# A four-layer graph network on one core: layer 2's sums and folds spread over its z tiles, layer 3's scaled masks made in layer 0

## The chip, the core and the metric

One core of one Trainium2 chip. The metric is the device time of one execution in microseconds (us), the median of several runs. The engines of the core work through programs of their own and wait for each other on semaphores: TensorE (PE; its weight loads are listed apart as PEld), VectorE (DVE), ScalarE (ACT), GpSimd (POOL) and SyncE (SP).

## What is computed

Four layers on one graph of 6250 nodes with 256 features and 106250 edges (padded to 49 x 17 tiles of 128), sorted by destination. Ahead of each layer h = relu(layernorm(x)), behind it x = x + layer(h). Cut to what matters here:

```
layer 0:  nb = segment_sum(edge_weight * h[src], dst)
          out = leaky(h @ W1.T + b1 + (nb + nb * h) @ W2.T + b2);  out / |out|
layer 1:  relu(h @ W1.T + segment_sum((h @ W2.T)[src], dst))
layer 2:  e = (relu(raw @ W_e1.T + b_e1) @ W_e2.T + b_e2) * gate;  e = e @ W_le.T + b_le
          aggr = segment_sum(relu(h[src] + e), dst)
          relu(layernorm((h + aggr) @ W_g1.T + b_g1)) @ W_g2.T + b_g2
layer 3:  tpw = mlp(edge_rbf)                       # 4 weights for each edge and channel
          x0, x1 = up(h)[src]
          m0 = tpw0 * x0 * sh0 + tpw3 * (x1 . sh1) / sqrt(3)
          m1 = tpw1 * x0 * sh1 + tpw2 * x1 * sh0
          A = segment_sum([m0, m1], dst) @ W_lin;  B = polynomial(A)
          o = B @ WB + h @ Wsc;  a norm over all nodes from mean(o0), var(o0), mean(|o1|^2)
```

## The kernel before, in words

**Passes, groups, windows.** Every layer runs 49 passes (`it`) over 17 edge tiles, in six groups k = 0 to 5 of 3, 3, 3, 3, 3 and 2 tiles (`GROUPS`). The destinations of a group lie in a window of 32 nodes. So a segment sum is a matmul with a mask: `ve_hot` (L1034) makes `hot[edge, 32]` by comparing the edge's place in the window with 0 to 31. In layer 0 a second product with the edge weight `ew` follows (L1041), in layer 3 a product with the four `sh` values of the edge into `hot4` (L1047). `pe_sum` (L622; L626 and L631 in layer 3) multiplies masks with gathered rows (layers 0 and 1), messages (layer 2) or products u (layer 3). The tiles of a group land side by side in PSUM. ACT copies them out (`act_parts`, L1463), `pe_fold` (L643) adds the tiles with a matmul by `stacked`, and DVE adds the result into `acc` (`ve_add`, L1060). The fold has one PSUM buffer: the fold of a group waits until the add of the group before has ended.

**Gathers.** POOL fetches one tile of rows per indirect DMA (L552), 17 in a pass. The rows of a group may be overwritten once its sum in the pass before is done, so POOL can be up to six groups ahead.

**Order of the work.** Each engine's order is written out by hand in `pe_edges`, `ve_edges` and `act_edges`. Node work of the pass before (the matmuls with the weights, layer norm, the table of the next layer) is mixed in at numbered positions: `node(2k)` and `node(2k+1)` in group k; positions from 12 on fall into the next pass (`PE_PARTS`, `ve_parts`, `ACT_PARTS`).

**Layers 0 and 1** also do work for later layers. An MLP on `rbf` (L668, ACT L1445 and L1447) gives r for layer 3. The z products of one group for layer 2 are made early: `pe_early_a` (L713) in group 3, `pe_early_z` in group 5, into PSUM banks `EARLY_BANK`; `ve_early_out` (L1083) copies the three z tiles out in group 0 of the next pass, behind three masks and `load_starts`, which loads the window starts into registers. The first MLP matmul of a pass waits for all three copies, as they share banks. `pe_keep_warm` (L855) issues matmuls whose result nobody reads, 4 a group in layer 0 and 2 in layer 1.

In DVE's program the beginning of a pass of layer 0 reads: masks of groups 0 and 1, mask of group 2, `load_starts`, `ve_early_out`, node work (`ve_norm`, L1209 to L1162), `ve_add` of group 4 of the pass before.

**Layer 2** makes z for the four other groups itself (`KEPT`): `pe_a` (L679), ACT relu twice, DVE's low part (L1068), `pe_z` (seven matmuls for each tile, L684 to L688). DVE adds z and the rows (L1105), ACT takes the relu (L1506). Groups 1 and 4 read the stored z. PE sums one group behind and folds two groups behind, at the same place in each group.

**Layer 3** makes tpw (`pe_tpw`, L732 and L733) and DVE the products u (L1121 to L1123). `node_sums` (L1244, L1246) adds up o and its square over the blocks for the norm. At the end `pe_final` adds both over the partitions.

The lines of PE's program in layers 2 and 3, in each group:

```
if l == 2 and k in KEPT:
    pe_a(pe, *next_kept(i, k))
    pe_z(pe, i, k)
...
if l >= 2:
    pe_fold_behind(pe, it, k, 2, first)
node(2 * k)
...
elif k:
    pe_sum(pe, l, it, k - 1, 0, 1)
```

Of the kernel before, what the change touches and what calls it, by code (L numbers as in the profile page):

```python
# [16 lines left out]
P = 128  # L17
# [19 lines left out]
EARLY_BANK = (3, 2, 0)  # L37
# [30 lines left out]
def build(nc, io, n_nodes, n_edges):  # L68
# [7 lines left out]
    with ExitStack() as ctx:  # L76
# [19 lines left out]
        zg_dram = nc.dram_tensor("zg", [NI, len(EARLY), P, 3 * D], F32, kind="Internal").ap()  # L96
        r3_dram = nc.dram_tensor("r3", [NI, 2, 2, C, MB * MW], F32, kind="Internal").ap()
# [24 lines left out]
        o_sum, o_sq = m_sums[:, 0:D], m_sums[:, D:2 * D]  # L122
# [18 lines left out]
        hot4 = arena[:, RING * 3 * 8 * C:RING * 3 * (8 * C + 4 * WIN)].rearrange("p (t k w) -> p t k w", t=RING * 3, k=4)  # L141
        rbf = arena[0:32, 0:MB * MW]
# [98 lines left out]
        zg_out = sem("zg_out")  # L241
        zg_in = [sem(f"zg_in{j}") for j in range(len(EARLY))]
# [54 lines left out]
        o_sqd = sem("o_sqd")  # L297
# [89 lines left out]
        def sp_sh(sp, half, i, it, nw):  # L387


            t0, n, groups = HALVES[half]  # L390
            if it is not None:
                sp.wait_ge(hot_ready, (it * NG + groups[-1] + 1) * nw)
# [3 lines left out]
        def sp_edges(sp, l, it, i, more):  # L396
# [28 lines left out]
        def sp_edges_3(sp, it, i, nw, left):  # L425

            if left:
                sp_indices(sp, 1, i + 1, it + 1)  # L430
                sp_r3(sp, i + 1, 0)
                sp_sh(sp, 0, i + 1, it, nw)
# [4 lines left out]
            if left:  # L437
                sp_sh(sp, 1, i + 1, it, nw)
# [54 lines left out]
        def sp_layer_3(sp, nw):  # L493
            a, z = layer_its[3]
            for half in range(2):
                sp_indices(sp, half, 0, a)
                sp_sh(sp, half, 0, None, nw)
# [8 lines left out]
        def sp_layer(sp, l, nw):  # L506
# [11 lines left out]
            for half in range(2):  # L518
                sp_indices(sp, half, 0, a if l else None)
            with sp.Fori(a, z - 1) as it:  # L520
                sp_edges(sp, l, it, it - a, True)
            sp_edges(sp, l, z - 1, z - 1 - a, False)
# [80 lines left out]
        def pe_sum(pe, l, it, k, w, nw):  # L603
# [9 lines left out]
            pe.wait_ge(hot_ready, (it * NG + k) * nw + (w + 1))  # L613
# [41 lines left out]
        def pe_mlp(pe, l, i, stage, m):  # L655
# [35 lines left out]
        def pe_z(pe, i, k):  # L691
# [4 lines left out]
            for t in range(GROUPS[k][1]):  # L696
# [103 lines left out]
        def pe_edges(pe, l, it, nw, node, first):  # L800
# [17 lines left out]
            if l == 2 and first:  # L818
                pe_a(pe, i, 0)
            for k in range(NG):  # L820
# [6 lines left out]
                if l == 2 and k in KEPT:  # L827
                    pe_a(pe, *next_kept(i, k))
                    pe_z(pe, i, k)
# [4 lines left out]
                if l >= 2:  # L834
# [14 lines left out]

        def pe_keep_warm(pe, n, it):  # L850

            pe.wait_ge(early_z_read, it * 3 + 1)
# [55 lines left out]
        def pe_final(pe):  # L908

            pe.wait_ge(o_summed, 2 * NB + 2)  # L910
            pe.matmul(ps_edge[:, 0, 0:D], ones[:, :], o_sum[:, :], start=True, stop=True)
            pe.matmul(ps_edge[:, 1, 0:D], ones[:, :], o_sq[:, :], start=True, stop=True).then_inc(f_mm, 1)
# [102 lines left out]
        def ve_hot(ve, l, it, k, w, nw):  # L1015
# [22 lines left out]
            part = q * nw + (w + 1)  # L1038
            if l == 0:
# [199 lines left out]
        def ve_node_sums(ve, l, b):  # L1239
# [3 lines left out]
            ve.wait_ge(o_summed, (b + 1) * 2)  # L1243
# [64 lines left out]
        def ve_edges(ve, l, it, nw, node, first):  # L1308
# [648 lines left out]
```

## Time and profile before

| | us |
|---|---|
| median of 3 runs | 5018.05 |
| lowest, highest | 5012.48, 5030.12 |
| the profiled execution | 5020.83 |
| its span, first to last instruction | 5018.9 |

| engine | busy, us | share of the span |
|---|---|---|
| PE | 4344.3 | 87% |
| POOL | 3257.3 | 65% |
| PEld | 2832.2 | 56% |
| DVE | 2796.3 | 56% |
| ACT | 2167.4 | 43% |

The mean granted clock of PE is 0.88 of 2.4 GHz. The busy share is an average over four layers with different work, so each layer is to be read by itself. "Idle before" names who released an engine from its wait, and "issue" is idle time in which the engine waited for nothing that the profile shows, its own sequencer's work (register loads) among it. Busy times of PE come from modelled ends of pipelined matmuls.

### The profile page before, as it was taken

The numbers are of one execution on the slowest core, as the hardware profiler recorded it, in microseconds if no ns is written. First come the engines' busy times: TensorE is split into PE (matmuls) and PEld (weight loads), VectorE is DVE, ScalarE is ACT, GpSimd is POOL, SyncE is SP. The second block draws the span as 40 slices with busy tenths as digits, with TensorE's granted clock in tenths as the row PEclk, the third lists the DMA queues.
The fourth block names the chain that finished last, engine by engine and source line by source line (L and its number), as shares of the span: only waits on it lengthen the run. The fifth ranks groups of instructions, "written<-read, shape, count | busy, mean of one in ns | idle before, by whom it ended". The sixth has DMA issues, their size and how long they took to land.

```text
span 5018.9 us, 116603 instructions
## 1 busy us (share of the span) xinstructions
PE 4344.3 (87%) x29767; PEld 2832.2 (56%) x29963; DVE 2796.3 (56%) x7953; ACT 2167.4 (43%) x4605; POOL 3257.3 (65%) x3346
## 2 busy tenths in 40 slices
PE   2899999999899999998899999899978888888883
PEld 1455555555455555554666666666656666666662
DVE  5344444444333333333566666666657888888886
ACT  2455555555345555554555555555541111111110
POOL 0777777776677777775666565666637677677761
PEclk7888898888889899888999999999988888888886
DMA  5555555555466666665555555555535555555552
GB/s 192 153 163 159 155 163 157 164 155 161 142 186 190 186 192 192 187 189 172 155 150 151 152 152 152 151 149 152 152 105 154 154 152 147 150 151 152 147 151 76
DMA packets 498849, 791.98 MB, mean 158 GB/s; under 512 B 157173, under 2 KB 366454, under 8 KB 498678
## 3 DMA queue, kind: packets, MB, share of 16 engines
q0 software_dynamic: 159936, 436.95, 30.9%
q1 hardware_dynamic: 199094, 181.07, 12.3%
q10 hardware_dynamic: 139776, 173.47, 10.6%
q8 instruction: 18, 0.29, 0.0%
q14 instruction: 25, 0.20, 0.0%
HBM read 636.96 MB, written 154.14 MB: 158 GB/s over the span
## 4 chain that ended last, share of the span: by engine, by line
PE 61%; DVE 12%; issue 11%; DVEq 6%; DMA 3%; POOL 3%; ACT 3%; SPq 0%; ACTq 0%; POOLq 0%
PE ps_fold L643 9%; PE ps_sum L622 8%; PE ps_edge L668 7%; PE ps_edge L855 6%; PE ps_node L568 4%; PE ps_node L569 4%; PE ps_edge L679 3%; POOL rows L552 3%; PE ps_sum L631 2%; PE ps_edge L684 2%; PE ps_edge L688 2%; PE ps_edge L687 2%; PE ps_edge L686 2%; DVEq L1305 2%; PE ps_sum L626 2%
## 5 line engine op out<-in xcount | busy, mean ns | idle before, releaser
L552 POOL DMA_INDIRECT rows<-table,idx x3332 | 3254.9, 977 | 1577.3 <-issue 1009.2
L1463 ACT COPY parts<-ps_sum 96x256 f32<-96x256 f32 (+1 forms) x1176 | 429.6, 365 | 1680.1 <-PE ps_sum L631 982.1
L643 PEld LDWEIGHTS ps_fold<-stacked,parts 96*128 96x128 f32 (+1 forms) x4704 | 671.1, 205 | 580.1 <-issue 354.9
L643 PE MATMUL ps_fold<-stacked,parts 96*128 96x32 f32 (+1 forms) x4704 | 754.9, 285 | 235.6 <-DVE acc L1060 210.6
L1060 DVE TENSOR_TENSOR acc<-acc,ps_fold 128x64 f32 x1176 | 258.0, 219 | 732.3 <-PE ps_fold L643 642.2
L622 PE MATMUL ps_sum<-rows,hot 128*32 128x256 f32 x4998 | 617.2, 431 | 21.7 <-DMA rows<-table,idx 20.0
L668 PE MATMUL ps_edge<-arena,m_sums 128*128 128x384 f32 (+1 forms) x882 | 440.9, 615 | 112.1 <-DVE zg_stage L1083 86.7
L1105 DVE SCALAR_TENSOR_TENSOR rows<-ps_edge,ew,rows 128x256 f32<-128x256 f32 x539 | 260.8, 484 | 345.0 <-PE ps_edge L688 290.4
L855 PE MATMUL ps_edge<-zeros,ident 128*128 128x512 bf16 x1274 | 404.7, 423 | 19.0 <-issue 11.2
L1506 ACT ACTIVATE rows<-rows 128x768 f32<-128x768 f32 (+1 forms) x294 | 237.7, 809 | 326.6 <-DVE rows L1105 323.3
L622 PEld LDWEIGHTS ps_sum<-rows,hot 128*32 128x32 f32 x4998 | 137.7, 113 | 352.7 <-issue 309.8
L1034 DVE TENSOR_TENSOR hot<-iota,rel 128x96 f32<-128x96 f32 (+1 forms) x1176 | 288.7, 251 | 59.1 <-issue 37.6
L732 PE MATMUL ps_edge<-m_hi,r_sb 128*128 128x256 f32 x833 | 269.1, 348 | 51.2 <-DVE arena L1123 46.5
L1447 ACT ACTIVATE arena<-ps_edge 128x384 f32<-128x384 f32 x441 | 216.7, 492 | 222.5 <-PE ps_edge L668 217.3
L687 PE MATMUL ps_edge<-wc_lo,split 128*128 128x256 f32 x1078 | 303.2, 281 | 0.0
L688 PE MATMUL ps_edge<-wc_hi,split 128*128 128x256 f32 x1078 | 303.1, 281 | 0.0
L686 PE MATMUL ps_edge<-wc_hi,split 128*128 128x256 f32 x1078 | 302.5, 281 | 0.0
L631 PE MATMUL ps_sum<-arena 128*32 128x128 f32 x4998 | 288.8, 308 | 0.0
L684 PE MATMUL ps_edge<-bc,ones 128*128 128x256 f32 x833 | 278.6, 334 | 5.2
L855 PEld LDWEIGHTS ps_edge<-zeros,ident 128*128 128x128 bf16 x1470 | 140.2, 106 | 251.5 <-issue 178.2
L1467 ACT ACTIVATE split<-ps_edge,be 128x384 fp32r<-128x384 f32 (+1 forms) x394 | 219.0, 556 | 135.0 <-PE ps_edge L679 115.7
L668 PEld LDWEIGHTS ps_edge<-arena,m_sums 128*128 128x128 f32 (+1 forms) x882 | 168.1, 220 | 182.2 <-DVE zg_stage L1083 98.6
(199 smaller groups left out, 7831.6 us busy)
## 6 DMA issues: line engine op xcount, KB each, us to landing
r<-arena ACTq DMA_DIRECT2D x294, 192.0 KB
r_sb<-r SPq DMA_DIRECT2D x294, 192.0 KB
rows<-table,idx POOLq DMA_INDIRECT x3332
zg<-zg_stage ACTq DMA_DIRECT2D x98, 384.0 KB
early_sb<-zg SPq DMA_DIRECT2D x98, 384.0 KB
arena<-in_raw SPq DMA_DIRECT2D x296, 96.0 KB
h_t_in<-h_t ACTq DMA_DIRECT2D x196, 128.0 KB
early_sb<-in_raw SPq DMA_DIRECT2D x196, 96.0 KB
```

The lines of the kernel that those rows point to most:

```text
L552: pool.indirect_dma_start(rows[:, t, :], None, table[l], bass.IndirectOffsetOnAxis(ap=idx[:, t:t + 1], axis=0)).then_inc(rows_in[k], 16)
L622: mm = pe.matmul(part(j), hot[:, t0 + j, :], rows[:, t0 + j, :], start=True, stop=True, skip_group_check=True)
L631: mm = pe.matmul(out, hot4[:, q, 1 + x, :], u_ring[:, q, 4 + x:8:3 - x, :], start=False, stop=(x == 2), skip_group_check=True)
L643: mm = pe.matmul(ps_acc[:, c, :], parts[0:n * WIN, k % 2, c * P:(c + 1) * P], stacked[0:n * WIN, :], start=True, stop=True, skip_group_che ...
L668: pe.matmul(ps_edge[:, m % 2, 0:MW], w[:, :], src, start=True, stop=True).then_inc(mlp_mm[stage], 1)
L684: pe.matmul(z, rounded(ones[:, :]), rounded(bc3[:, :]), start=True, stop=False)
L686: pe.matmul(z, rounded(hi[:, c, :]), rounded(wc_hi[:, c, :]), start=False, stop=False)
L687: pe.matmul(z, rounded(hi[:, c, :]), rounded(wc_lo[:, c, :]), start=False, stop=False)
L688: mm = pe.matmul(z, rounded(lo[:, c, :]), rounded(wc_hi[:, c, :]), start=False, stop=(c == 1))
L855: pe.matmul(ps_edge[:, 3, :], ident[:, 0:P // 2].bitcast(BF16), zeros[:, :, :].rearrange("p c n -> p (c n)").bitcast(BF16), start=True, st ...
L1034: ve.tensor_tensor(hot[:, t0:t0 + n, :], iota[:, :].unsqueeze(1).broadcast_to([P, n, WIN]), where.unsqueeze(2).broadcast_to([P, n, WIN]), ...
L1463: act.copy(parts[0:n * WIN, k % 2, :], ps_parts[0:n * WIN, :]).then_inc(parts_out, 1)
```

## The change

1. Layer 0 makes `mask x sh` for layer 3: DVE multiplies the plain mask by `sh` into `hot4_stage` (a ring of three groups), ACT stores it in `hot4_dram`, and layer 3 loads it back through ACT's queue, two groups ahead. `ve_hot` is no longer called in layer 3. The loads of `sh` on SP move from layer 3 to layer 0.
2. `ve_early_out` moves from group 0 of the next pass to the end of group 5 of its own pass (layers 0 and 1). The banks change, and the first MLP matmul waits for the first copy alone.
3. In layer 2 PE's order is written out anew (`pe_edges_2`): no fold or sum stands in groups 1 and 4, they stand between and behind the z tiles of the other groups. The calls of `act_parts` and `ve_add` are moved to match.
4. In layer 3 ACT writes o0 and the square of o1 into one tile, and there is one running sum instead of two.

```diff
 EARLY_A, EARLY_LO, EARLY_Z = 3, 4, 5
-EARLY_BANK = (3, 2, 0)
+ADDED_LATE = ((-2,), (), (-1,), (1,), (), (3,))
+EARLY_BANK = (0, 3, 2)
...
+        hot4_dram = nc.dram_tensor("hot4", [NI + 1, NG, P, 3 * 4 * WIN], F32, kind="Internal").ap()
...
+        hot4_stage = arena[:, 11 * MW:14 * MW].rearrange("p (t k w) -> p t k w", t=RING * 3, k=4)
...
 # sp_edges
             if more:
                 for half in range(2):
                     sp_indices(sp, half, i + 1, it + 1)
+                if l == 0 and nw == 1:
+                    for half in range(2):
+                        sp_sh(sp, half, i + 1, lambda k: (hot4_made, i * NG + k))
...
 # pe_sum
-            pe.wait_ge(hot_ready, (it * NG + k) * nw + (w + 1))
+            if l == 3 and nw == 1:
+                pe.wait_ge(hot4_in[k % RING], (it - a) * 32 + (k // RING) * 16 + 16)
+            else:
+                pe.wait_ge(hot_ready, (it * NG + k) * nw + (w + 1))
...
 # pe_mlp, stage 0
-                pe.wait_ge(early_z_read, (layer_its[l][0] + i) * 3 + 3)
+                pe.wait_ge(early_z_read, (layer_its[l][0] + i) * 3 + 1)
...
+        def pe_edges_2(pe, it, node, first):
+            i = it - layer_its[2][0]
+            if first:
+                pe_a(pe, i, 0)
+            pe_a(pe, i, 2)
+            pe_z(pe, i, 0)
+            if not first:
+                pe_fold(pe, it - 1, 4, 0, 1)
+            node(0)
+            if not first:
+                pe_sum(pe, 2, it - 1, 5, 0, 1)
+            node(1)
+            node(2)
+            node(3)
+            pe_a(pe, i, 3)
+            pe_z(pe, i, 2, (0, 1))
+            pe_sum(pe, 2, it, 0, 0, 1)
+            pe_z(pe, i, 2, (2,))
+            if not first:
+                pe_fold(pe, it - 1, 5, 0, 1)
+            node(4)
+            pe_sum(pe, 2, it, 1, 0, 1)
+            node(5)
+            pe_a(pe, i, 5)
+            pe_z(pe, i, 3)
+            pe_fold(pe, it, 0, 0, 1)
+            node(6)
+            pe_sum(pe, 2, it, 2, 0, 1)
+            pe_fold(pe, it, 1, 0, 1)
+            node(7)
+            node(8)
+            node(9)
+            pe_a(pe, i + 1, 0)
+            pe_z(pe, i, 5, (0,))
+            pe_sum(pe, 2, it, 3, 0, 1)
+            pe_z(pe, i, 5, (1,))
+            pe_fold(pe, it, 2, 0, 1)
+            node(10)
+            pe_sum(pe, 2, it, 4, 0, 1)
+            pe_fold(pe, it, 3, 0, 1)
+            node(11)
...
 # pe_keep_warm
-            pe.wait_ge(early_z_read, it * 3 + 1)
+            pe.wait_ge(early_z_read, it * 3 + 2)
...
 # ve_hot, behind the mask
+            if l == 0 and nw == 1:
+                slot = ring_of(k)
+                ve.wait_ge(hot_part, part)
+                ve.wait_ge(sh_in[k // 3], i * 16 + 16)
+                ve.wait_ge(hot4_out[k % RING], (i * 2 + k // RING) * 16 + 16)
+                pass_waits(ve)
+                ve.tensor_tensor(hot4_stage[:, slot:slot + n, :, :], hot[:, t0:t0 + n, :].unsqueeze(2).broadcast_to([P, n, 4, WIN]),
+                                 sh[:, t0:t0 + n, :].unsqueeze(3).broadcast_to([P, n, 4, WIN]), ALU.mult).then_inc(hot4_made, 1)
+                ve.wait_ge(hot4_made, i * NG + k + 1)
             if l == 0:
                 ve.wait_ge(hot_part, part)
                 ve.tensor_tensor(hot[:, t0:t0 + n, :], hot[:, t0:t0 + n, :],
...
 # ve_node_sums
             ve.tensor_tensor(o_sum[0:m, :], o_sum[0:m, :], t_out[0:m, :], ALU.add).then_inc(o_summed, 1)
-            ve.wait_ge(o_sqd, b + 1)
-            ve.tensor_tensor(o_sq[0:m, :], o_sq[0:m, :], h_new[0:m, :], ALU.add).then_inc(o_summed, 1)
...
 # ve_edges
                 if l == 2:
                     ve_msg(ve, i, it, k)
+                    if k == 3:
+                        ve_add(ve, l, it, 0, 0, 1, starts[2])
+                    if k == 5:
+                        ve_add(ve, l, it, 2, 0, 1, starts[4])
...
-                if l < 2 and k == 0 and not first:
-                    ve_early_out(ve, it - 1)
                 if l == 3:
-                    if k == 0:
-                        ve_hot(ve, l, it, 0, 0, 1)
                     ve_u(ve, i, it, k, 1)
                 node(2 * k)
-                if l == 3 and k + 1 < NG:
-                    ve_hot(ve, l, it, k + 1, 0, 1)
                 if k == 0 and l == 3:
                     starts = load_starts(ve, i, NG)
-                if k >= LAG or not first:
+                if l == 2:
+                    for g in ADDED_LATE[k]:
+                        if g >= 0 or not first:
+                            ve_add(ve, l, it, g, 0, 1, starts[g + LAG])
+                elif k >= LAG or not first:
                     ve_add(ve, l, it, k - LAG, 0, 1, starts[k])
                 node(2 * k + 1)
+                if l < 2 and k == EARLY_Z:
+                    ve_early_out(ve, it)
...
 # act_edges, layer 2
+                    if k == 2:
+                        act_parts(act, it, 0, 0, 1)
+                    if k == 5:
+                        act_parts(act, it, 3, 0, 1)
                     node(2 * k)
                     act_relu_msg(act, i, k)
-                    act_parts_behind(act, it, k, first)
+                    if k == 0 and not first:
+                        act_parts(act, it - 1, 5, 0, 1)
+                    if k in (2, 3, 5):
+                        act_parts(act, it, k - 1, 0, 1)
...
 # act_edges, layer 3
                     act_parts_behind(act, it, k, first)
+                    if k or not first:
+                        act_hot4_in(act, *((i, k + 2) if k + 2 < NG else (i + 1, k + 2 - NG)))
...
 # act_edges, layers 0 and 1
+                    if l == 0 and k == 0:
+                        act_hot4_out(act, i, 0)
+                    if l == 0 and k + 1 < NG:
+                        act_hot4_out(act, i, k + 1)
```

## Rows read from the trace of the kernel before

**Rows 1.** Busy time by engine in a stretch of each layer: busy us (instructions), PEclk, DMA share, GB/s.

```profile
250.00:1250.00 1000.00, 929.42 (x5077) 512.13 (x5164) 424.54 (x1476) 553.92 (x1043) 718.55 (x739) 0.89 0.55 159
1350.00:2350.00 1000.00, 956.05 (x5199) 552.79 (x5290) 362.28 (x1197) 519.20 (x1058) 759.95 (x780) 0.90 0.64 189
2500.00:3700.00 1200.00, 1085.13 (x7336) 755.31 (x7334) 767.98 (x2066) 702.88 (x1495) 725.30 (x748) 0.94 0.52 152
3900.00:4900.00 1000.00, 854.49 (x8698) 671.06 (x8699) 822.13 (x2135) 158.03 (x500) 703.01 (x712) 0.87 0.52 150
```

**Rows 2.** Lines once per pass, layers 0, 2, 3: ns min/median/max, first to last start (us).

```profile
L1213 DVE SCALAR_TENSOR_TENSOR x_all<-y,small,x_all x49: 483/485/486, 179.9 to 1276.2; 128x256 f32 x47, 128x256 f32<-128x256 f32 x2
...
L1235 DVE TENSOR_TENSOR x_all<-x_all,y x49: 424/426/427, 2442.7 to 3743.8; 128x256 f32 x47, 128x256 f32<-128x256 f32 x2
...
L1289 DVE TENSOR_TENSOR y<-rowc,h_new_t x49: 210/217/219, 3810.1 to 4943.1; 128x64 f32<-128x64 f32 x49
```

**Rows 3.** POOL's waits in layer 1 (1350 to 2350): us in total, times, longest us.

```profile
POOL rows L552 <- issue: 223.1, 732, 0.3
...
POOL rows L552 <- PE ps_sum L622: 6.1, 20, 0.3
```

**Rows 4.** DVE at a seam of layer 0, timeline: start us, us, line, [idle before <- releaser].

```profile
711.55 0.26 DVE L1034 TENSOR_TENSOR hot<-iota,rel 128x96 f32<-128x96 f32 x1 [0.29 <-issue]
711.94 0.26 DVE L1041 TENSOR_TENSOR hot<-hot,ew 128x96 f32<-128x96 f32 x1
...
713.14 0.26 DVE L1041 TENSOR_TENSOR hot<-hot,ew 128x96 f32<-128x96 f32 x1
714.85 1.09 DVE L1083 COPY zg_stage<-ps_edge 128x256 f32<-128x256 f32 x3 [1.45 <-issue]
715.86 0.14 DVE L1209 TENSOR_SCALAR small<-small 128x1 f32<-128x1 f32 x1
...
717.87 0.22 DVE L1060 TENSOR_TENSOR acc<-acc,ps_fold 128x64 f32 x1
```

**Rows 5.** PE in layer 0, timeline: the same seam, and ahead and behind one fold in two passes running.

```profile
703.47 0.63 PE L643 MATMUL ps_fold<-stacked,parts 96*128 96x32 f32 x4
...
713.38 0.63 PE L622 MATMUL ps_sum<-rows,hot 128*32 128x256 f32 x4
...
716.00 0.91 PE L668 MATMUL ps_edge<-arena,m_sums 32*128 32x384 f32 x2 [1.43 <-DVE zg_stage L1083]
...
718.37 0.63 PE L643 MATMUL ps_fold<-stacked,parts 64*128 64x32 f32 x4
...
724.12 0.63 PE L643 MATMUL ps_fold<-stacked,parts 96*128 96x32 f32 x4
```

**Rows 6.** Busy time, granted clock (third from the right) in slow stretches of layers 0 and 3.

```profile
759.20:769.60 10.40, 10.18 (x33) 4.63 (x28) 2.69 (x12) 5.18 (x10) 7.82 (x9) 0.51 0.56 165
...
4312.40:4319.60 7.20, 6.63 (x45) 5.36 (x45) 6.59 (x15) 0.64 (x2) 5.50 (x6) 0.53 0.48 138
```

**Rows 7.** Groups by line and form, layer 3: count | busy us, mean ns | idle before.

```profile
L1047 DVE TENSOR_TENSOR arena<-hot,sh 128x384 f32<-128x384 f32 x210 | 117.2, 558 | 8.3
...
L1034 DVE TENSOR_TENSOR hot<-iota,rel 128x96 f32<-128x96 f32 x209 | 53.0, 253 | 13.1 <-PE ps_sum L631 13.1
```

**Rows 8.** PE's waits in layer 3 (3900 to 4900): us in total, times, longest us.

```profile
PE ps_fold L643 <- DVE acc L1060: 80.5, 42, 2.0
PE ps_edge L732 <- DVE arena L1123: 33.8, 42, 1.1
```

**Rows 9.** DVE at a seam of layer 3, timeline: the add of group 4's fold.

```profile
4309.67 0.22 DVE L1060 TENSOR_TENSOR acc<-acc,ps_fold 128x64 f32 x1 [0.97 <-issue]
```

**Rows 10.** PE's waits in layer 2 (2500 to 3700): us in total, times, longest us.

```profile
PE ps_fold L643 <- DVE acc L1060: 108.1, 88, 1.3
```

**Rows 11.** ACT and PE in group 1 of a pass of layer 2, timeline.

```profile
3014.45 0.38 ACT L1532 ACTIVATE y_t<-ps_tp 128x256 f32<-128x256 f32 x1
...
3015.22 0.60 PE L643 MATMUL ps_fold<-stacked,parts 64*128 64x32 f32 x4 [1.27 <-DVE acc L1060]
```

More of the change, by code:

```diff
@@ L241, in build @@
         zg_out = sem("zg_out")
+        hot4_made = sem("hot4_made")
+        hot4_out = [sem(f"hot4_out{j}") for j in range(RING)]
+        hot4_in = [sem(f"hot4_in{j}") for j in range(RING)]
         zg_in = [sem(f"zg_in{j}") for j in range(len(EARLY))]
@@ L296, in build @@
         o_copied = sem("o_copied")
-        o_sqd = sem("o_sqd")
         o_kept = sem("o_kept")
@@ L385, in sp_indices, with sp_sh, sp_edges @@
             sp.dma_start(idx[:, t0:t0 + n], io["src"][:, bass.ds(i * TPI + t0, n)]).then_inc(idx_in[half], 16)
-        def sp_sh(sp, half, i, it, nw):
+        def sp_sh(sp, half, i, used):
             t0, n, groups = HALVES[half]
-            if it is not None:
-                sp.wait_ge(hot_ready, (it * NG + groups[-1] + 1) * nw)
+            if used is not None:
+                sp.wait_ge(*used(groups[-1] + 1))
                 pass_waits(sp)
             sp.dma_start(sh[:, t0:t0 + n, :], io["sh"][:, bass.ds(i * TPI + t0, n), :]).then_inc(sh_in[half], 16)
-        def sp_edges(sp, l, it, i, more):
+        def sp_edges(sp, l, it, i, nw, more):
             for m in MLP_IN[l]:
@@ L425, in sp_edges_3, with used @@
         def sp_edges_3(sp, it, i, nw, left):
+            def used(k):
+                return hot_ready, (it * NG + k) * nw
             if left:
@@ L431, in sp_edges_3 @@
                 sp_r3(sp, i + 1, 0)
-                sp_sh(sp, 0, i + 1, it, nw)
+                if nw > 1:
+                    sp_sh(sp, 0, i + 1, used)
                 sp_r3(sp, i + 1, 1)
@@ L436, in sp_edges_3 @@
                 sp_indices(sp, 0, i + 2, it + 2)
-            if left:
-                sp_sh(sp, 1, i + 1, it, nw)
+            if left and nw > 1:
+                sp_sh(sp, 1, i + 1, used)
         def sp_raw(sp, i, groups):
@@ L496, in sp_layer_3 @@
                 sp_indices(sp, half, 0, a)
-                sp_sh(sp, half, 0, None, nw)
+                if nw > 1:
+                    sp_sh(sp, half, 0, None)
             sp.wait_ge(zg_read, NI * 2 + 2)
@@ L689, in z_products, with pe_z @@
             return mm
-        def pe_z(pe, i, k):
+        def pe_z(pe, i, k, tiles=None):
             j = KEPT.index(k)
             pe.wait_ge(r_lo_done, i * NZ + j + 1 + 2)
-            for t in range(GROUPS[k][1]):
+            for t in tiles or range(GROUPS[k][1]):
                 q = KEPT_FROM[j] + t
@@ L817, in pe_edges @@
                 return
-            if l == 2 and first:
-                pe_a(pe, i, 0)
+            if l == 2:
+                pe_edges_2(pe, it, node, first)
+                return
             for k in range(NG):
@@ L1604, in act_close @@
                 act_zg_out(act, l, layer_its[l][1] - 1)
+            if l == 0:
+                for k in range(2):
+                    act.dma_start(hot4_dram[NI, k, :, :], hot4_stage[:, ring_of(k):ring_of(k) + 3, :, :].rearrange("p t k w -> p (t k w)")).then_inc(hot4_out[k], 16)
             if l >= 2:
@@ L1659, in act_layer @@
                     act.wait_ge(s_pstore_t[half], stored(half))
+            if l == 1 and nw == 1:
+                for j in range(RING):
+                    act.wait_ge(hot4_out[j], (NI * 2 + (j < 2)) * 16 + 16)
             if l == 2:
@@ L1666, in act_layer @@
                 act.wait_ge(table_out, 16 * 3 * NB + 16)
+            if l == 3 and nw == 1:
+                act.wait_ge(z_done, NI * ZT + ZT)
+                act.wait_ge(r_lo_done, NI * NZ + 1 + 2)
+                for k in range(RING):
+                    act_hot4_in(act, 0, k)
             run_layer(act, l, nw, act_edges, ACT_PARTS[l], act_close)
@@ L1846, in program @@
                     act_layer(act, l, nw)
+                if nw == 1:
+                    for j in range(2):
+                        act.wait_ge(hot4_in[j], (NI * 2 + 1) * 16)
             branch(act, program)
```

46 lines of the change are left out of this document (26 added, 20 removed).

## The prediction, made blind

> **What bounds the kernel now.** The four layers run one after the other, 49 passes of 17 tiles each, so I cut the trace by layer. First the busy times by stretch [rows 1]: in layers 0 to 2 TensorE (PE) is busy for 90% and more, in layer 3 for 85%, with the granted clock at 0.89, 0.90, 0.94 and 0.87. Then the first and last start of a line that runs once per pass [rows 2]: (1276.2 - 179.9)/48 = 22.84 us a pass in layer 0, 27.11 in layer 2 and 23.60 in layer 3. With 21.8 for layer 1 (below), 49 passes of each are 4672 us; the rest is setup, closings and the end.
>
> The gathers on POOL are a floor. In layer 1 POOL starts 780 gathers in 1000 us [rows 1], and hardly any of its idle time is a wait for PE: 6 us against 223 us of issue [rows 3]. So a gather takes 1.28 us and a pass 17 x 1.28 = 21.8 us. Layer 1 is POOL-bound; layer 3 can't go far below that.
>
> Layers 0, 2 and 3 are bound by PE's own stream and short waits in it. At the seam of two passes of layer 0 the timeline of VectorE (DVE) [rows 4] and of PE [rows 5] must be read side by side. DVE makes three masks of the new pass (711.55 to 713.40; .60 us from one to the next), loads the window starts into registers (the 1.45 us of "issue" ahead of 714.85), copies three z tiles out of PSUM, finishes node work from 715.86, and at 717.87 adds the fold of group 4 of the pass before. PE waits 1.43 us at 716.00 for those copies, and at 718.37 starts the next fold (group 5), which may start only when that add has ended, at 718.09. That chain of DVE is hidden by 0.28 us.
>
> Such a wait has a second price. At 759.2 us PE's clock falls to its lower level (1.2 of 2.4 GHz; a mean of 0.51 over 10.4 us [rows 6]), behind a wait of the same kind. A mean of 0.89 says that 22% of layer 0, 5.0 us of a pass, runs at half rate. Layer 3 has a 7.2 us stretch [rows 6]; 0.87 is 26% of 23.6, 6.1 us, about one such stretch in each pass.
>
> **Part 1: layer 0 makes the products mask x sh.** Six more DVE products a pass, stored by ACT. Duration from layer 3, same shapes: 0.558 us [rows 7]. The old multiply by ew starts 0.39 us behind the mask, as it waits for it [rows 4]; the product now stands between, and the multiply waits for it too, so each mask costs 0.56 + 0.12 = 0.68 us more. That is 3.9 us a pass on an engine busy for 42%. But three of the six lie at the seam: +2.0 us.
>
> The early z copies also move from behind the register loads to the end of the pass before. PE no longer waits 1.43 us at its first MLP matmul. But DVE's program is in order: it now stands still until the last z tile is done, about 713.3 (PE's next matmul starts at 713.38), and the masks and loads that ran beside z come after it. The new seam, from z's end Z: copy and branch 0.8, three masks 3 x 1.28 = 3.85, register loads 1.45, node work 2.0, add 0.2, together Z + 8.3. It was Z + 4.8. PE gets to that fold at Z + 3.5, since its wait at 716.00 is gone, and now waits 4.8 us. The fold moves from Z + 5.05 to Z + 8.4: **+3.3 us a pass**. Behind it in PE's queue stand every MLP, sum and node matmul of the pass; ACT's copies and POOL's next gathers wait for those sums. A pass at the full clock takes 724.12 - 703.47 = 20.65 us today [rows 5], so it becomes 24.0.
>
> The clock: today's waits of 1.4 us cost 22.84 - 20.65 = 2.2 us a pass. For a wait of 4.8 us there is no row. Low end 0: 24.0 us, +57 us over the layer. High end: the 10.4 us stretch in each pass, 5.2 us: 29.2, +310 us. I take one 7.2 us stretch per pass as in layer 3, the nearest row with a wait in each pass, less the part that falls into the wait itself (about 1 us): 3.1. Layer 0 goes to 27.0, **+4.2 x 49 = +204 us**. The Trainium skill, "TensorE: Matmul & The Clock Gate", section on HAM oscillation, says that a gap that recurs in each loop pass makes each pass begin again on the slow clock; layer 3's stretch in each pass agrees. If instead only the old mean of 2.2 us held, layer 0 would come to 26.2 us, +165.
>
> Other things of this part are hidden. ACT's six stores a pass stand where it waits for sums. SP's two sh loads wait for products made a good half pass before they are used. The 54.6 MB written here and read in layer 3 add about 49 GB/s to 159, to 208; layer 1 has 189 with share 0.64 and PE is not starved there [rows 1, 3]. If that cover fails, each mask waits for a store of three groups earlier. "DMA: Bandwidth & Descriptors" (the Trainium skill, section on issuing engines) says that all issuers share the same 16 DMA engines, which speaks against the change. I give it no term, but a rival.
>
> **Part 2: layer 3 loses the masks.** Six masks and products go, 5 x 0.81 and a smaller sixth, some 4.6 us a pass [rows 7], and one of two running sums. On the path is only what stands ahead of the fold's add: PE waits there for 1.9 us a pass (80.5/42) and for 0.8 on the u products (33.8/42) [rows 8]. Ahead of the add at 4309.67 stand mask and product of group 1 (0.81 us), then the register loads [rows 9], which stay; with some 0.2 us of group 0 I take 1.0 us. The wait for u follows from that same add and stays. The reads (ACT, three groups ahead, ACT busy for 16%) are early enough. **-1.0 x 49 = -49 us**. Ends: 0 if PE then waits for something else, and -91 us if the slow stretch goes as well (23.6 to POOL's floor, 21.75).
>
> **Part 3: layer 2's new order.** PE loses 108.1/88 = 1.23 us at two folds of each pass [rows 10]. The folds go elsewhere, but the next thing in the queue takes up most of each wait. At 3015.22 it is the second node matmul, which needs ACT's copy of 3014.45 to 3014.83 [rows 11], so it saves 0.3. At group 4 it is the node block: it needs masks, layer norm scale and the add of group 1, now with one more add (0.22 us) ahead, +0.1. So -0.2 us by order, and -0.3 as a chance that the half-rate stretch (6% of clock, up to 1.6 us) becomes rarer: **-25 us**, ends +10 and -80.
>
> **Small.** Layer 1: POOL-bound, its masks are plain (no product, no ew) and the new seam stays covered: -5 (ends 0, -20). The end has one matmul pair and one sum less, -2.
>
> **Sum**: 5020.8 (profiled execution: span 5018.9 and 1.9 around it) + 204 - 5 - 25 - 49 - 2 = 5144; the median of the three runs is 3 us lower: **5141 us**.
>
> **Rivals.**
> 1. The wait comes, but the clock charges nothing new: layer 0 at 24.0 to 25.2, +57 to +115; with the rest, 4995 to 5050. For: much of the slow stretch could fall into the wait. Against: waits of 1.4 us already cost 2.2. Chance 0.15.
> 2. Faster: the clock decides for the change. In layer 3 the stretch after group 1's fold goes and the pass meets POOL's floor (-91); in layer 2 likewise (-80); layer 0 stays at +57 to +115. About 4940. It decides if the remaining waits (2.9 us a pass in layer 3) no longer lower the clock and layer 0 costs under 3.4 us a pass. Against: the two waits in layer 3 stand close together and only one gets shorter. Chance 0.12.
> 3. The traffic counts: PE or DVE wait for rows or for read masks, gathers slow down. 30 to 100 us on top: about 5210. Against: layer 1's row. Chance 0.06.
> 4. It does not do what it says, the seam being covered by something that I read wrongly, all else as forecast: 4940 to 5000. Chance 0.04. What speaks against is the margin of 0.28 us.
> Forecast: 0.63.
>
> **Numbers.** The forecast's own range is 5060 to 5235. I leave out about 0.1 below and 0.08 above: 4990 to 5235. A difference of 0.3% (15 us) is about what a measurement can tell from none. Faster by more (below 5003): rivals 2 and 4 and a little of 1, 0.17; within: 0.06, from rival 1; slower: 0.77.
>
> **What would show it.** Right: PE waits at the fold for DVE's add by 4 to 5 us once in each pass of layer 0; the wait at the first MLP matmul is gone; L1213's line gives 26 to 28 us a pass; a slow stretch follows each wait; layer 3's DVE share falls from 82% to about 66% and its pass to 22.5 or so; POOL waits for sums in layer 0. Wrong: a pass of layer 0 under 24 us, a fold there that starts within 6 us of the last z tile, or layer 3 at 21.8 with the clock near 1.

## The result and the profile after

The changed kernel takes **5217.4 us** (median of 4 runs, 5214.4 to 5218.2); the kernel before took 5018.1 beside it. The ratio is 1.0402, 95% interval 1.0376 to 1.0428: 199 us more, of which the prediction had 123. The profiled execution has a span of 5216.0 us at a mean granted clock of 0.877. Line numbers in each fence are those of its own kernel.

The stretches of the four layers, as in [rows 1]: us, then busy us (instructions) of PE, its weight loads, DVE, ACT and POOL, then PEclk, DMA share, GB/s.

```profile
300.00:1300.00 1000.00, 788.07 (x4372) 438.12 (x4372) 480.26 (x1461) 469.60 (x881) 595.74 (x622) 0.88 0.58 177
1550.00:2550.00 1000.00, 960.20 (x5324) 546.03 (x5323) 376.78 (x1204) 519.07 (x1063) 757.50 (x783) 0.91 0.65 190
2700.00:3900.00 1200.00, 1109.60 (x7330) 775.13 (x7331) 769.20 (x2066) 696.22 (x1495) 757.82 (x747) 0.94 0.52 152
4100.00:5100.00 1000.00, 860.43 (x8704) 678.73 (x8705) 638.47 (x1589) 162.68 (x503) 672.33 (x712) 0.86 0.65 195
```

And the lines that run once per pass, as in [rows 2]:

```profile
L1288 DVE SCALAR_TENSOR_TENSOR x_all<-y,small,x_all x49: 483/485/486, 187.5 to 1480.7; 128x256 f32 x47, 128x256 f32<-128x256 f32 x2
...
L1310 DVE TENSOR_TENSOR x_all<-x_all,y x49: 425/426/427, 2640.8 to 3941.3; 128x256 f32 x47, 128x256 f32<-128x256 f32 x2
...
L1362 DVE TENSOR_TENSOR y<-rowc,h_new_t x49: 214/219/221, 4008.8 to 5139.4; 128x64 f32<-128x64 f32 x49
```

Over 48 intervals a pass of layer 0 takes 26.94 us (22.84 before), of layer 2 27.09 (27.11), of layer 3 23.55 (23.60). Layer 0 holds the whole difference: 4.10 x 49 = 201 us. In layer 3 DVE's share fell from 82% to 64% and the pass did not get shorter.

One seam of layer 0, DVE's timeline, to be laid beside [rows 4]. The last z tile ends at about 646.2 us.

```profile
646.39 0.42 DVE L1158 COPY zg_stage<-ps_edge 128x256 f32<-128x256 f32 x1 [0.40 <-PE ps_edge L706]
647.03 0.26 DVE L1099 TENSOR_TENSOR hot<-iota,rel 128x96 f32<-128x96 f32 x1 [0.21 <-PE ps_sum L640]
647.65 0.56 DVE L1111 TENSOR_TENSOR arena<-hot,sh 128x384 f32<-128x384 f32 x1 [0.36 <-DVE hot L1099]
648.33 0.26 DVE L1116 TENSOR_TENSOR hot<-hot,ew 128x96 f32<-128x96 f32 x1
...
651.04 0.26 DVE L1116 TENSOR_TENSOR hot<-hot,ew 128x96 f32<-128x96 f32 x1
652.43 0.15 DVE L1284 TENSOR_SCALAR small<-small 128x1 f32<-128x1 f32 x1 [1.13 <-issue]
...
654.47 0.22 DVE L1135 TENSOR_TENSOR acc<-acc,ps_fold 128x64 f32 x1
```

PE at the same seam, to be laid beside [rows 5]:

```profile
646.17 0.62 PE L640 MATMUL ps_sum<-rows,hot 128*32 128x256 f32 x4
...
647.28 0.91 PE L686 MATMUL ps_edge<-arena,m_sums 32*128 32x384 f32 x2
...
649.09 0.63 PE L640 MATMUL ps_sum<-rows,hot 128*32 128x256 f32 x6
654.74 1.06 PE L661 MATMUL ps_fold<-stacked,parts 64*128 64x32 f32 x4 [5.02 <-DVE acc L1135]
655.73 1.65 PE L686 MATMUL ps_edge<-arena,m_sums 128*128 128x384 f32 x2
...
660.11 0.89 PE L686 MATMUL ps_edge<-arena,m_sums 128*128 128x384 f32 x2
```

Three times mask, product and multiply (647.03 to 651.3), the register loads (1.13 of issue), the node part, the add: PE stands still for 5.02 us, and the first fold starts 8.6 us behind z. The pair of MLP matmuls behind it takes 1.65 us, and the next pair of the same shape, at 660.11, takes 0.89: the first ran at the lower clock. POOL, whose next gathers wait for the sums, waits for them 218.0 us between 300 and 1200 (77.5 before). The windows of a slow stretch in layer 0 and one in layer 3, as in [rows 6]:

```profile
652.40:659.20 6.80, 4.46 (x13) 2.22 (x16) 4.08 (x15) 2.65 (x5) 1.71 (x2) 0.50 0.34 104
4509.20:4516.40 7.20, 6.11 (x41) 4.84 (x42) 5.07 (x10) 1.09 (x3) 4.00 (x6) 0.53 0.63 190
```

PE's waits in layer 0 (300 to 1300 us): us in total, times, longest.

```profile
PE ps_fold L661 <- DVE acc L1135: 185.5, 37, 5.1
PE ps_node L583 <- DVE q_t L1215: 31.4, 36, 1.2
```

PE's waits in layer 3 (4100 to 5100), to [rows 8]; below, those in layer 2 (2700 to 3900), to [rows 10].

```profile
PE ps_fold L661 <- DVE acc L1135: 56.3, 42, 1.3
PE ps_edge L750 <- DVE arena L1198: 47.1, 42, 1.2
```

```profile
PE ps_tp L778 <- ACT h_new L1643: 49.7, 44, 1.1
PE ps_node L583 <- ACT y_t L1620: 40.4, 44, 0.9
```

In layer 3 the wait at the fold fell from 1.92 to 1.34 us a pass, and that for the u products rose from 0.80 to 1.12. In layer 2 the fold waits (2.46 us a pass) are gone, and two others stand in their place, 2.05 us a pass.

### The profile page after: what moved, and what is told of

It reads as the page before. It is cut to its first block, busy times and chain, and to the rows that moved or that the text cites. A ratio compares the mean times of both kernels' runs of the same rounds, so it can differ in the third digit from the quotient of the medians.

```text
span 5216.0 us, 118070 instructions
## 1 busy us (share of the span) xinstructions
PE 4379.4 (84%) x29961; PEld 2857.2 (55%) x29961; DVE 2759.8 (53%) x7610; ACT 2166.1 (42%) x4605; POOL 3241.4 (62%) x3346
## 4 chain that ended last, share of the span: by engine, by line
PE 60%; issue 10%; DMA 9%; DVE 8%; POOL 5%; DVEq 3%; ACT 2%; ACTq 1%; SPq 1%; POOLq 0%
PE ps_fold L661 8%; PE ps_sum L640 6%; PE ps_edge L686 6%; POOL rows L567 5%; PE ps_edge L921 4%; DMA h_t_in<-h_t 4%; PE ps_node L583 4%; PE ps_edge L697 3%; PE ps_edge L705 3%; PE ps_edge L706 3%; PE ps_edge L704 3%; PE ps_edge L702 3%; PE ps_node L584 3%; PE ps_sum L649 3%; PE ps_sum L644 2%
## 5 line engine op out<-in xcount | busy, mean ns | idle before, releaser
L640 PE MATMUL ps_sum<-rows,hot 128*32 128x256 f32 x4998 | 577.8, 405 | 22.0 <-DMA rows<-table,idx 20.6
L921 PE MATMUL ps_edge<-zeros,ident 128*128 128x512 bf16 x1470 | 459.3, 427 | 0.0
L750 PE MATMUL ps_edge<-m_hi,r_sb 128*128 128x256 f32 x833 | 280.5, 359 | 68.6 <-DVE arena L1198 61.9
L649 PE MATMUL ps_sum<-arena 128*32 128x128 f32 x4998 | 277.7, 299 | 0.0
L649 PEld LDWEIGHTS ps_sum<-arena 128*32 128x32 f32 x4998 | 223.3, 122 | 73.9 <-issue 23.6
L750 PEld LDWEIGHTS ps_edge<-m_hi,r_sb 128*128 128x128 f32 x833 | 191.1, 229 | 130.4 <-DVE arena L1198 91.6
```

The lines of the kernel that those rows point to most:

```text
L640: mm = pe.matmul(part(j), hot[:, t0 + j, :], rows[:, t0 + j, :], start=True, stop=True, skip_group_check=True)
L649: mm = pe.matmul(out, hot4[:, q, 1 + x, :], u_ring[:, q, 4 + x:8:3 - x, :], start=False, stop=(x == 2), skip_group_check=True)
L750: pe.matmul(out, both, rounded(m4_hi[:, :]), start=True, stop=False)
L921: pe.matmul(ps_edge[:, 3, :], ident[:, 0:P // 2].bitcast(BF16), zeros[:, :, :].rearrange("p c n -> p (c n)").bitcast(BF16), start=True, st ...
```

## The experiments

Passes are read from the same three once-per-pass lines in every kernel. Ratios are against the kernel before, run beside each.

**1. The early copies put back in the changed kernel.**

```
-EARLY_BANK = (0, 3, 2)
+EARLY_BANK = (3, 2, 0)
...
+                if l < 2 and k == 0 and not first:
+                    ve_early_out(ve, it - 1)
...
-                if l < 2 and k == EARLY_Z:
-                    ve_early_out(ve, it)
```

> The changed kernel with the early copies of layers 0 and 1 put back where they were (in group 0 of the next pass, behind the masks of groups 0 to 2, banks 3, 2, 0, the MLP's first stage waiting for all three). Seam theory (VectorE's chain between the last z tile and the first fold is what layer 0 pays for): the masks no longer start behind the copies but up to 2 us before them, so the fold that starts 8.6 us after z in the changed kernel starts 7 us after it, the pass falls from 26.9 to 25 us (24.5 to 26), the kernel to 5125 us (5100 to 5175). Layers 1 to 3 keep 21.6, 27.1 and 23.9. Rival A, the queues (the six stores on ScalarE's queue and their traffic set the pass): nothing changes, 26.9 and 5217. Rival B, the copies are all of it and the products are hidden: the pass goes back to 22.9 and the kernel to 5025.

Measured: 5223.7 us, 1.0424 (1.0381 to 1.0467); layer 0 26.98 us. The number is rival A's; its reason, the queues, fell later with runs 3 and 7. The seam theory had expected 25 us and missed. PE's waits in layer 0 (300 to 1300), and two lines of DVE's timeline at a seam:

```profile
PE ps_edge L686 <- DVE zg_stage L1158: 147.0, 37, 4.0
```

```profile
652.10 1.09 DVE L1158 COPY zg_stage<-ps_edge 128x256 f32<-128x256 f32 x3 [1.45 <-issue]
...
657.20 0.56 DVE L1111 TENSOR_TENSOR arena<-hot,sh 128x384 f32<-128x384 f32 x1 [1.69 <-DMA hot<-arena]
```

The wait has moved from the fold to the first MLP matmul and is 4 us long: masks, products and register loads now delay the copies in place of the add. So for the changed kernel the place of the copies is neutral. The second line shows a product that waits for the store of its buffer. PE's waits hold none for a mask, and the pass is no longer than without this wait (26.94), so it is off the path.

**2. The copies moved alone, in the kernel before.**

> The kernel before with the early copies of layers 0 and 1 alone moved to the end of the pass, ahead of the next pass's masks (banks 0, 3, 2, waits to match); no products, no stores, layer 3 and layer 2 as before. Seam theory, by the terms of the prediction: copy 0.8, three masks of 0.6, register loads 1.45, node work 2.0 and the add stand behind the last z tile, so the fold starts 6.3 us behind it in place of 5.05, and with the clock the pass grows from 22.84 to 24.1 (23.7 to 25): kernel 5075 us (5055 to 5120). Rival A, now that putting the copies back in the changed kernel took nothing off (26.98 against 26.94): the place of the copies is neutral, since what they delay in one order they wait for in the other: 22.9 and 5020. Rival B, the wait at the first MLP matmul that goes was what started the slow stretches: under 22.3, 4985.

Measured: 5034.9 us, 1.0055 (1.0033 to 1.0077); layer 0 23.37 us. PE's waits there (300 to 1200):

```profile
PE ps_fold L643 <- DVE acc L1060: 97.4, 39, 2.6
```

+0.53 us a pass, less than half of the expected 1.25 and between the seam theory and rival A. The fold's wait of 2.5 us takes the place of the 1.43 at the MLP. From runs 1 and 2, in us a pass: copies alone +0.53, products alone (with stores) +4.14, both +4.10. The products with their stores are the cost (runs 3 and 7 tell these two apart); the two numbers don't add up, since one chain of waits replaces the other.

**3. The products made, but not stored or read.** Stores, reads and their waits go; layer 3 makes masks and products itself again, from sh loaded once more. Layer 0's products are dropped.

```
-                    if l == 0 and k + 1 < NG:
-                        act_hot4_out(act, i, k + 1)
...
-                    if k or not first:
-                        act_hot4_in(act, *((i, k + 2) if k + 2 < NG else (i + 1, k + 2 - NG)))
```

> The changed kernel with layer 0's products made and then dropped: no stores, no reads, and layer 3 makes masks and products itself as before (sh is loaded in both layers). VectorE's seam in layer 0 is as in the changed kernel, ScalarE's queue is free of the stores. Seam theory: layer 0 stays at 26.9 less the part that ScalarE's queue adds through the late load of h_t (PE waits 0.85 us a pass for q_t, of which the clock's answer is none): 26.1 (25.8 to 26.9). Rival, the traffic or the queue carries most of it: layer 0 under 25 us, and the kernel under 5120. Layer 3 goes back to 23.6 in both, which is no change, since its moved masks gave nothing in the changed kernel; kernel 5177 us (5150 to 5220).

Measured: 5218.6 us, 1.0410 (1.0385 to 1.0434); layer 0 26.94 us, layer 3 23.56. PE's waits in layer 0, and its busy times (both 300 to 1200):

```profile
PE ps_fold L656 <- DVE acc L1129: 160.9, 33, 4.9
```

```profile
300.00:1200.00 900.00, 739.07 (x3925) 404.96 (x3924) 437.31 (x1317) 418.75 (x793) 540.15 (x561) 0.85 0.46 135
```

The same stretch of the changed kernel:

```profile
300.00:1200.00 900.00, 707.43 (x3927) 393.16 (x3926) 433.32 (x1317) 422.49 (x790) 537.64 (x561) 0.88 0.58 176
```

The traffic fell from 176 to 135 GB/s and the pass did not move by 0.01 us. The wait for q_t is gone, yet my 26.1 was wrong: the granted clock fell from 0.88 to 0.85, and PE was busy for 31.6 us more with the same matmuls, 0.95 us a pass, about as much as the wait had cost. Why the clock answers so stays open. The Trainium skill, "DMA: Bandwidth & Descriptors" (section on issuing engines), says that all issuers share the same 16 DMA engines. In this run that sharing shows no cost: the pass is the same with 0.58 and with 0.46 of their time taken.

**4. TensorE kept busy in its waits**, in the changed kernel. The added matmuls write parts of PSUM that nothing else uses at the time.

```
+            for _ in range(n):
+                pe.matmul(out, ident[:, 0:P // 2].bitcast(BF16),
+                          zeros[:, 0, :].bitcast(BF16), start=True, stop=True, skip_group_check=True)
...
                     pe_sum(pe, l, it, k, 0, 1)
+                    if l == 0 and k == 0:
+                        pe_fill(pe, ps_edge[:, 3, 0:D], 40)
                     pe_fold_behind(pe, it, k, 1, first)
```

> The changed kernel with TensorE kept busy in the waits that stand ahead of its slow stretches, nothing else altered: 40 matmuls of 256 columns (4.3 us at 2.4 GHz) between sum(0) and the fold of group 5 in each pass of layer 0, 8 ahead of the second half of the node part and 10 ahead of the transposes in layer 2, 10 ahead of the fold of group 5 and 8 ahead of the third block of products in layer 3. Clock theory (each pass loses what its one slow stretch takes, the wait itself stays): layer 0 loses its 6.8 us stretch at half rate and falls from 26.9 to 24.2 us (23.8 to 25), layer 2 its 3.6 us stretch, 27.1 to 26.0, layer 3 its 7.2 us stretch, 23.9 to 22.4 (21.8 to 23); the kernel to 4965 us (4930 to 5050). Rival A, the clock is a symptom and VectorE's chain sets the pass: the granted clock goes to 1.0 and no pass changes by more than 0.3 us, 5217. Rival B, the added matmuls push the folds back: each pass longer by 0.3 to 1 us, over 5240.

Measured: 4911.8 us, 0.9805 (0.9766 to 0.9845); layer 0 24.50 us, layer 2 25.77, layer 3 21.10. The stretches of layers 0, 2 and 3:

```profile
300.00:1300.00 1000.00, 956.12 (x6334) 601.53 (x6415) 525.54 (x1611) 512.11 (x968) 676.19 (x687) 1.00 0.63 194
...
2700.00:3700.00 1000.00, 996.14 (x7135) 710.14 (x7136) 674.62 (x1813) 606.85 (x1311) 694.16 (x656) 1.00 0.53 160
3900.00:4700.00 800.00, 751.04 (x8484) 596.58 (x8479) 567.07 (x1425) 146.40 (x453) 605.42 (x639) 1.00 0.71 219
```

The clock stays at 1.00 in all three, the chain of DVE is as long as before (the fold starts 8.6 us behind z, at 663.45 for 654.88), and 306 us go. The clock's part is 2.44 us a pass in layer 0, 1.32 in layer 2 and 2.45 in layer 3. The Trainium skill, "TensorE: Matmul & The Clock Gate" (section on HAM oscillation), has a kernel that ran 1.70 times as fast once its loop no longer let TensorE idle in each step. The traces here agree in kind, with waits of 0.9 to 5 us: filled as here (6% of the time) or taken away as in run 7.

**5. The same with the kernel before**: 12 such matmuls ahead of the first MLP matmul of layer 0, 18 and 8 in layer 3.

> The kernel before with added matmuls of 256 columns in its waits: 12 in layer 0 ahead of the first MLP matmul of the pass (it waits 1.43 us there), 18 ahead of the fold of group 5 and 8 ahead of the third block of products in layer 3. Clock theory: layer 0 loses its slow stretches and comes to the 20.65 us of a pass at the full clock or to the gathers' floor, 21.5 (21.0 to 22.0); layer 3, with its waits kept and its 7.2 us stretch gone, 21.5 (21.1 to 22.6), as in the changed kernel with such matmuls; kernel 4860 us (4830 to 4930). Rival A, layer 3's VectorE (19.4 us of a pass busy) is what its pass meets next: over 22.6 there, 4900 to 4950. Rival B, no effect: 5010.

Measured: 4863.6 us, 0.9694 (0.9662 to 0.9725); layer 0 21.37 us, layer 3 21.74. One of its four executions took 6022.8 us at a granted clock of 0.639 and is not in the ratio. The 17 executions of the other kernels with added matmuls (runs 4 and 10) had none like it, and its cause is open.

**6. Only the register loads moved**, in the changed kernel: in layer 0 to the end of the pass before, in layer 3 ahead of the first products.

```
+                if l == 3 and k == 0:
+                    starts = load_starts(ve, i, NG)
                 if l == 3:
                     ve_u(ve, i, it, k, 1)
                 node(2 * k)
-                if k == 0 and l == 3:
-                    starts = load_starts(ve, i, NG)
...
+                if l == 0 and k == EARLY_Z:
+                    load_starts(ve, i + 1, NG)
```

> The changed kernel with the register loads of the window starts alone moved: in layer 0 to the end of the pass before (ahead of the early copies), in layer 3 ahead of the first products. It takes 0.9 to 1.4 us out of each chain to the fold's add and nothing else. Seam theory: the fold's wait of layer 0 shrinks from 5.0 to about 3.9 us, the pass from 26.9 to 25.8 (25.4 to 26.2), layer 3 from 23.6 to 22.6 (21.1 to 23.6, the low end if its slow stretch goes too); kernel 5115 us (5040 to 5180). Rival, the fold waits for something else by then: 26.9, 23.6 and 5217.

Measured: 5055.5 us, 1.0097 (1.0062 to 1.0133); layer 0 26.11 us, layer 3 21.13. Layer 3's stretch, and PE's waits in it (4150 to 4950):

```profile
4150.00:4950.00 800.00, 693.42 (x7796) 546.34 (x7790) 565.08 (x1425) 145.33 (x449) 605.93 (x638) 0.98 0.71 219
```

```profile
PE ps_edge L750 <- DVE arena L1198: 59.6, 64, 2.2
...
PE ps_fold L661 <- DVE acc L1135: 5.3, 30, 0.2
```

Layer 0 gains 0.83 us a pass for 1.1 us off the chain (PE's wait at the fold goes from 5.0 to 3.9 us). Layer 3 gains 2.42 us for the same: the wait at the fold is gone, that for the products remains (59.6 us over about 38 passes, 1.6 each), and the clock goes from 0.86 to 0.98. That is the gain which the change by itself did not reach.

**7. Nothing taken away, only the order changed**, in the changed kernel. Besides the lines below, the register loads move as in run 6, ACT issues each store at the end of its group, and in layer 3 the products of group 1 and the add of group 4 go ahead of the node part.

```
+                if l == 0 and k == 0:
+                    if not first:
+                        ve_add(ve, l, it, -2, 0, 1, starts[0])
+                    ve_hot(ve, l, it, 1, 0, 1)
                 node(2 * k)
...
+                elif l == 0:
+                    if k >= LAG or (k and not first):
+                        ve_add(ve, l, it, k - LAG, 0, 1, starts[k])
+                    if 0 < k and k + 1 < NG:
+                        ve_hot(ve, l, it, k + 1, 0, 1)
```

> The changed kernel with VectorE's order altered and not one operation less. Layer 0: the window starts are loaded at the end of the pass before, only mask 0 stands ahead of the add of group 4, mask 1 and the node part follow it, mask k+1 is made behind the add of group k-2, and ScalarE issues each store at the end of its group, behind the load of h_t. Layer 3: window starts first, the add of group 4 ahead of the node part, products of group 1 ahead of it too. Seam theory: the fold that starts 8.6 us after z starts 3 us after it, its wait of 5.0 us is gone and with it most of the slow stretch, so layer 0 falls to 22.5 us a pass (21.8 to 23.5), under the 22.84 of before; layer 3 loses its waits of 1.3 and 1.2 us and falls from 23.9 to 22.3 (21.7 to 23.2); the kernel to 4930 us (4890 to 5010). Rival, VectorE's added 2.0 us a pass or the traffic counts as such, wherever it stands: layer 0 stays over 25 us and the kernel over 5120.

Measured: 4855.1 us, 0.9692 (0.9653 to 0.9731); layer 0 22.07 us, layer 3 21.08. DVE's timeline at a seam, and PE's fold there:

```profile
648.87 0.26 DVE L1099 TENSOR_TENSOR hot<-iota,rel 128x96 f32<-128x96 f32 x1 [0.21 <-PE ps_sum L640]
649.49 0.56 DVE L1111 TENSOR_TENSOR arena<-hot,sh 128x384 f32<-128x384 f32 x1 [0.36 <-DVE hot L1099]
650.17 0.26 DVE L1116 TENSOR_TENSOR hot<-hot,ew 128x96 f32<-128x96 f32 x1
650.62 0.22 DVE L1135 TENSOR_TENSOR acc<-acc,ps_fold 128x64 f32 x1 [0.19 <-issue]
...
652.14 0.15 DVE L1284 TENSOR_SCALAR small<-small 128x1 f32<-128x1 f32 x1
```

```profile
651.50 0.63 PE L661 MATMUL ps_fold<-stacked,parts 64*128 64x32 f32 x4
```

One mask stands ahead of the add and the fold no longer waits. All products, stores and loads are still there, at 218 GB/s (300 to 1200 us), and 4.87 us of the pass are gone. Of these the register loads are worth 0.83 (run 6), and the stores' new place hardly any, as taking the stores away altogether gave nothing (run 3). So where the products stand costs most of the 4.10 us. A small rest stays with the change: run 8 has the same order without it (no products, the early copies in their old place) and comes to 21.62 us, 0.45 less. One wait that is new against the changed kernel is VectorE's for the store of a buffer (layer 0, 300 to 1200), 1.5 us each; whether it makes the 0.45 us no run shows.

```profile
DVE arena L1111 <- DMA hot<-arena: 51.3, 34, 1.9
```

**8. The same order in the kernel before** (no moved masks, and still two running sums).

> The kernel before, none of the change in it, with VectorE's order altered as in the last run of the first call: in layer 0 the window starts loaded at the end of the pass before, one mask ahead of the seam, the add of group 4 ahead of the node part, mask k+1 behind the add of group k-2; in layer 3 window starts, then products and the add of group 4 ahead of the node part. Seam theory (the order is worth the time, not the moved products): layer 0 22.0 us (21.7 to 22.4) as there, layer 3 22.0 (21.1 to 22.8), since VectorE is busy for 19.4 us of a pass there; kernel 4900 us (4860 to 4950). Rival A, the 4855 of that run needed the masks of layer 3 made elsewhere: layer 3 stays over 23 and the kernel over 4940. Rival B, the order does as much alone: layer 3 at 21.1, kernel 4855.

Measured: 4958.2 us, 0.9900 (0.9865 to 0.9936); layer 0 21.62 us, layer 3 23.56. Layer 0 gains 1.22 us a pass by the order alone; for layer 3 it is rival A. PE's waits in layer 3 (3900 to 4800):

```profile
PE ps_fold L643 <- DVE acc L1060: 71.6, 37, 2.0
```

The wait of 1.94 us is still there, one fold later: two masks with products now stand between the two adds. So without its masks (and one running sum) layer 3 is 2.5 us a pass shorter in this order (21.08 in run 7), clock included.

**9. Layer 2's new order alone**, in the kernel before.

> The kernel before with layer 2's new order alone (sums, folds, copies of parts and adds spread over blocks of z tiles). Theory: the new order takes 0.4 us a pass from the wait for y_t and lays it down at the next wait, layer 2 stays at 27.1 us a pass and the kernel at 5018 us (5005 to 5030). Rival A, as the prediction had it: 0.5 us a pass less, 26.6, and 4993. Rival B, the new order costs in layer 2 what the masks gave back there: over 27.4, and 5035.

Measured: 5002.3 us, 0.9985 (0.9964 to 1.0007); layer 2 27.09 us. No difference.

**10. Combinations.** First run 7 with the added matmuls of layer 2; then the same with mask 1 behind the node part, since ACT waited for that part's variance (ACT's timeline of the first of them):

```profile
657.06 0.29 ACT L1669 ACTIVATE small<-small,eps 128x1 f32<-128x1 f32 x1 [1.41 <-DVE small L1247]
```

> The reordered changed kernel of the first call (4855 us) with the added matmuls of layer 2 alone (8 and 10 of 256 columns in a pass). Clock theory: layer 2 loses its slow stretch as before, 27.1 to 25.8 us a pass, 64 us, and nothing else changes: layer 0 22.1, layer 1 21.6, layer 3 21.1, kernel 4791 us (4775 to 4815). Rival, the gains don't add, since a layer 2 without slow stretches meets another wait: 4830 or more.

Measured: 4798.2 us, 0.9585 (0.9550 to 0.9619); layer 0 22.00 us, layer 2 25.72, layer 3 21.03.

> The fastest kernel so far (reordered, matmuls added in layer 2, 4798 us) with the node part of layer 0 put ahead of mask 1 again, only the add of group 4 staying ahead of it: ScalarE waited 1.41 us a pass for the node part's variance and copied the sums late, so TensorE waited 0.86 us for those copies and 0.84 us for the MLP's activations. Theory: both waits shrink by about 1 us together and the pass falls from 22.0 to 21.4 (21.1 to 21.8), kernel 4770 us (4755 to 4795). Rival, the gathers' floor is reached already: 22.0, 4798.

Measured: **4778.6 us, 0.9534** (0.9512 to 0.9556), the fastest of all; layer 0 21.72 us (21.4 was expected), layer 3 21.06. Last, the kernel before with layer 0's order, layer 2's order and the added matmuls of layers 2 and 3:

> What the same remedies give without the moved masks: the kernel before, with layer 0's reordered VectorE (mask 1 behind the node part), layer 2's new order with the added matmuls, and the added matmuls of layer 3 (18 and 8). By the passes measured apart: layer 0 21.5 us, layer 2 25.75, layer 3 21.74, layer 1 21.7; kernel 4795 us (4775 to 4825). Theory: the masks made in layer 0 are worth the difference of layer 3 alone, 21.74 - 21.06 = 0.7 us a pass, less 0.2 us in layer 0, some 25 us in all, so this one ends 15 to 30 us behind the 4778.6 of the fastest kernel so far. Rival A: the moved masks are worth nothing once the clock stays up, 4778 or less. Rival B: they are worth more, since VectorE at 90% stops this one: over 4840. One execution in four of the kernel before with added matmuls took 6022.8 us at a granted clock of 0.639; if that comes from the added matmuls, one or two of the executions here show it too.

Measured: 4803.7 us, 0.9581 (0.9555 to 0.9606); layer 0 21.51 us, layer 2 25.73, layer 3 21.75. So the best kernel with the moved masks is 25 us ahead of the best one without them, as expected. This is near what can be told apart, as the two intervals just meet, and the two kernels also mend layer 3 in different ways (by order there, by added matmuls here). None of its executions showed the clock of 0.639.

## Why the forecast was right, and where its sizes were not

The sign held, and so did the mechanism of layer 0: its seam takes more than all else gives back. The gains of layers 2 and 3 did not come, and 5217 lies near the upper end of the range (5235). Step by step:

- **The chain of layer 0**, forecast Z + 8.4 and a wait of 4.8 us: measured Z + 8.6 and 5.0. Run 7 shows that this chain is the cause: with every product kept, but only one of the three left ahead of the add, the pass is 22.07. That the copies' move is part of the cost did not hold: the products alone cost +4.14 (run 1), the move alone +0.53 (run 2), both +4.10.
- **The clock of layer 0**, forecast 3.1 us a pass: 2.44 (run 4). The slow stretch is 6.8 us long, near the 7.2 that I took, but 2.3 us of it fall into the wait (652.40 to 654.74) where I took 1: (6.8 - 2.3)/2 = 2.2. Without the clock's part the pass is 24.50, forecast 24.0. The two errors cancel, and that 204 us meets 201 is luck.
- **Left out**: the load of h_t on ACT's queue lands later behind the stores, and PE waits 0.85 us a pass for q_t. I had costed the stores at nothing, as hidden. They were not hidden, yet run 3 takes them and the wait away and gains nothing, as the clock is lower there by as much.
- **Layer 3**, forecast -49 us, measured -2: the term that failed. I took 1.0 us off the wait at the fold; 0.6 came off. The idle time of the register loads ahead of the same add, which I had left as it was, grew from the 0.97 us of [rows 9] to 1.27:

```profile
4506.98 0.22 DVE L1135 TENSOR_TENSOR acc<-acc,ps_fold 128x64 f32 x1 [1.27 <-issue]
```

Another 0.3 us went into the next wait, that for the products u, which I had also left as it was, and a slow stretch of 7.2 us still followed in each pass. The mechanism of rival 2 is real (runs 4 and 6: 21.1 us), but the change stops about 1 us of chain short of it. And 21.75 us was no floor: the 21.06 us a pass of the fastest kernel is a gather each 1.24 us.

- **Layer 2**, forecast -25, measured -1 in the trace and none in run 9: of the folds' 2.46 us of waits 2.05 came back as two others, the pass stayed as it was, and so did the clock (0.94). My 0.5 us a pass had no row for its clock part.
- **Layer 1 and the end** are small, as forecast: POOL starts 783 gathers in 1000 us against 780.
- **Rival 3**, the traffic: out as a cost of the change, by run 3. **Rival 1**, a clock that charges nothing new: out, by run 4. **Rival 4**: out, by the two timelines above.

The miss of 76 us is thus mostly layer 3 (47) and layer 2 (24), gains expected from waits that in good part only moved on.

## What to carry to other kernels

Where an engine runs in program order, ask what stands between the last input and the one small operation that the critical engine waits for: moving work off such stretches (run 7) was worth 239 us in layer 0 and 121 in layer 3, while in that order the whole change costs layer 0 only 0.45 us a pass (22.07 against 21.62). A shorter wait need not be a gain: layer 3's went from 1.92 to 1.34 us and the pass stayed, so look at which wait comes next and whether the clock still falls behind it. Before work is moved between layers, try what the same stall costs when it is filled or reordered; the kernel before had some 150 us in it (run 5).

## What was not expected of the hardware

- Waits of 1.3 and 1.1 us in a pass of 23.6 us go with 7.2 us at half rate in every pass; with the first of them gone and 1.6 us of the second left, the clock is 0.98 (run 6), and with 1.0 and 0.65 us left in run 7 it is 0.97. Why these small differences decide stays open.
- A wait taken away can be given back by the clock: 0.85 us less waiting a pass, the clock 0.88 to 0.85, and the pass equal to 0.01 us (run 3).
- 40 added matmuls, 4.5 us of PE's time in each pass, made a pass of layer 0 shorter by 2.44 us (run 4).
